# Moving the tap sums of an FFN/attention kernel to other places, with four buffers

### Which function is being tuned?

```python
q = _causal_conv1d(_causal_conv1d(q, qc1_w, qc1_b, N_HEADS), qc2_w, qc2_b, 1)   # 3 taps, 1024 x 1024
```

### What does the change do?

The jobs get other places. Four are done in the B/C stage (five before); their first two loads now wait for the input `x`, and all of them are loaded into the two early buffers. Nine (4 to 12) are done in the first FFN, from its thirteenth tile on, and three (13 to 15) after the three `w_lo` of the first QKV tiles, in the norm. No job stands between later `w_lo`. The late jobs have four buffers: the two of before and two more, `taps_first`, that lie over `qp`. ScalarE and GpSimd wait for all stores of `mixed` before they write to attention's tensors, ScalarE at the start of `att_act` (before: at the third unit of v) and GpSimd before it zeroes the pads.

```diff
         m.rq = sb("rq", [P, MQ, NC, 2], scope=scope)
         m.k_mean = sb("k_mean", [P, T], scope=scope)
         with ExitStack() as inner:
+            with ExitStack() as late:
+                m.taps_first = sb("taps_first", [P, 2, TAPS, 512], scope=late)
             m.qp = sb("qp", [P, MQ, 2, T + 2], F32R, inner)
             m.qph, m.qpl = m.qp[:, :, 0, :], m.qp[:, :, 1, :]
             m.v_0 = sb("v_0", [P, 2 * V_COLS], F32R, inner)
@@ -340,8 +342,8 @@
                 s.n_ready, s.n_clamped, s.t_sin, s.q_final, s.tr_mm, s.pv_mm, s.o_lo, s.stored]
     s.el_loaded = [ctx.enter_context(nc.semaphore(f"el_loaded{i}")) for i in range(2)]
     s.ec_loaded = [ctx.enter_context(nc.semaphore(f"ec_loaded{i}")) for i in range(4)]
-    s.mixed_stored = [ctx.enter_context(nc.semaphore(f"mixed_stored{i}")) for i in range(2)]
-    s.taps_loaded = [ctx.enter_context(nc.semaphore(f"taps_loaded{i}")) for i in range(2)]
+    s.mixed_stored = [ctx.enter_context(nc.semaphore(f"mixed_stored{i}")) for i in range(4)]
+    s.taps_loaded = [ctx.enter_context(nc.semaphore(f"taps_loaded{i}")) for i in range(4)]
     s.q_loaded = [ctx.enter_context(nc.semaphore(f"q_loaded{i}")) for i in range(QRING)]
     s.w_loaded = [ctx.enter_context(nc.semaphore(f"w_loaded{i}")) for i in range(RAW)]
     return s
@@ -435,44 +437,44 @@
 
 
 N_MIX = 16
-MIX_EARLY = 5
+MIX_EARLY = 4
 
 
 def mix_buffer(m, job):
-    return (m.taps_early if job < MIX_EARLY else m.taps_late)[:, job % 2, :, :]
+    return (m.taps_early if job < MIX_EARLY else m.taps_late if job % 4 < 2 else m.taps_first)[:, job % 2, :, :]
 
 
 def mix_load(sp, m, s, job):
 
-    if job >= 2:
-        sp.wait_ge(s.mixed_stored[job % 2], job // 2 * 32)
-    if job == MIX_EARLY:
+    if job in (2, 3):
+        sp.wait_ge(s.mixed_stored[job - 2], 32)
+    elif job >= 4:
+        sp.wait_ge(s.mixed_stored[job % 4], job // 4 * 32)
         sp.wait_ge(s.st_back, KX)
     mt, kh = divmod(job, 2)
     for tap in range(TAPS):
-        sp.dma_start(mix_buffer(m, job)[:, tap, :], m.A["wf"][WF_C2 + mt * 6 + tap * 2 + kh]).then_inc(s.taps_loaded[job % 2], 16)
+        sp.dma_start(mix_buffer(m, job)[:, tap, :], m.A["wf"][WF_C2 + mt * 6 + tap * 2 + kh]).then_inc(s.taps_loaded[job % 4], 16)
 
 
 def mix_store(sp, m, s, job):
 
     mt, kh = divmod(job, 2)
     sp.wait_ge(s.mixed_ready, (job + 1) * TAPS)
-    sp.dma_start(m.mixed[mt * 4 + kh], mix_buffer(m, job)[:, 2, :]).then_inc(s.mixed_stored[job % 2], 16)
-    sp.dma_start(m.mixed[mt * 4 + 2 + kh], mix_buffer(m, job)[:, 1, :]).then_inc(s.mixed_stored[job % 2], 16)
-
-
-def mix_next(sp, m, s, job):
-
-    mix_store(sp, m, s, job)
-    if 1 <= job and job + 1 not in (MIX_EARLY, MIX_EARLY + 1, N_MIX):
-        mix_load(sp, m, s, job + 1)
+    sp.dma_start(m.mixed[mt * 4 + kh], mix_buffer(m, job)[:, 2, :]).then_inc(s.mixed_stored[job % 4], 16)
+    sp.dma_start(m.mixed[mt * 4 + 2 + kh], mix_buffer(m, job)[:, 1, :]).then_inc(s.mixed_stored[job % 4], 16)
+
+
+def mix_steps(sp, m, s, place):
+
+    for what, job in place:
+        (mix_load if what == "load" else mix_store)(sp, m, s, job)
 
 
 def mix(pool, m, s, job, part):
 
     g = mix_buffer(m, job)
     if part == 0:
-        pool.wait_ge(s.taps_loaded[job % 2], (job // 2 + 1) * TAPS * 16)
+        pool.wait_ge(s.taps_loaded[job % 4], (job // 4 + 1) * TAPS * 16)
         ins = pool.tensor_tensor(g[:, 0, :], g[:, 0, :], g[:, 2, :], ALU.add)
     elif part == 1:
         pool.wait_ge(s.mixed_ready, job * TAPS + 1)
@@ -489,12 +491,16 @@
             mix(pool, m, s, job, part)
 
 
-MIX_IN_BC = {8: (0, 1), 12: (2,), 17: (3,), 21: (4,)}
-MIX_IN_FFN = {9: 5, 15: 6, 21: 7, 27: 8, 33: 9, 39: 10}
-MIX_IN_QKV = {1: 11, 3: 12, 5: 13, 7: 14, 9: 15}
-
-
-MIX_AT = {i: (job, part) for job, at in ((2, (0, 1, 2)), (3, (6, 7, 9)), (4, (13, 14, 15))) for part, i in enumerate(at)}
+MIX_IN_BC = {RAW - 1: (("load", 0), ("load", 1)), 8: (("store", 0), ("load", 2), ("store", 1), ("load", 3)),
+             14: (("store", 2),), 18: (("store", 3),)}
+MIX_IN_FFN = {12: (("load", 4), ("load", 5)), 17: (("load", 6),), 22: (("load", 7),),
+              27: (("store", 4), ("load", 8)), 32: (("store", 5), ("load", 9)), 37: (("store", 6), ("load", 10)),
+              41: (("store", 7), ("load", 11))}
+MIX_IN_QKV = {1: (("store", 8), ("load", 12)), 3: (("store", 9), ("load", 13)),
+              5: (("store", 10), ("load", 14), ("store", 11), ("load", 15)) + tuple(("store", job) for job in range(12, 16))}
+
+
+MIX_AT = {i: (job, part) for job, at in ((2, (0, 1, 2)), (3, (6, 7, 9))) for part, i in enumerate(at)}
 
 
 def load_tile(sp, m, s, at, n, src):
@@ -1965,6 +1971,8 @@
 def att_act(act, m, s, b):
     at = At(act, b)
     row = number(act, b * NF)
+    for i in range(4):
+        act.wait_ge(s.mixed_stored[i], N_MIX // 4 * 32)
     for i in range(N_QKV):
         act.wait_ge(s.qkv_scaled, b * N_QKV + (i + 1))
         bank = m.ps[:, i % 4, :]
@@ -1981,9 +1989,6 @@
 
         act.wait_ge(s.v_dve, b * MQ + (t + 1))
         act.wait_ge(s.v_pool, b * MQ + (t + 1))
-        if t == 2:
-            for i in range(2):
-                act.wait_ge(s.mixed_stored[i], N_MIX // 2 * 32)
         act.activation(v_all(m, t, 0), v_full(m, t), ACT.Copy).then_inc(s.v_hi, 1)
 
     for i in range(N_C1):
@@ -2278,6 +2283,8 @@
     at = At(pool, b)
     pool.wait_ge(s.ln_mm, (b + 1) * 4)
     pool.sem_inc(s.pads_free, 1)
+    for i in range(4):
+        pool.wait_ge(s.mixed_stored[i], N_MIX // 4 * 32)
     pool.memset(m.qp[:, :, :, 0:PAD].bitcast(F32), 0.0).then_inc(s.pads_zeroed, 1)
     pool.memset(m.q1[:, :, 0:PAD], 0.0).then_inc(s.pads_zeroed, 1)
     for x in (m.kph, m.kpl, m.k1h, m.k1l):
@@ -2285,8 +2292,6 @@
     pool.memset(m.vT[:, :, 0:1], 0.0).then_inc(s.pads_zeroed, 1)
     for k in range(RING, N_QKV + N_C1 + N_KC2):
         make_lo(pool, m, s, at, A_QKV + k)
-        if k in (4, 6, 8):
-            mix_all(pool, m, s, b, (11 + k // 2,))
         t = k - N_QKV - MK - RING
         if 0 <= t < MQ:
 
@@ -2322,9 +2327,9 @@
     for k in range(before_c2):
         load_tile(sp, m, s, at, A_QKV + k, m.A["wf"][N_MAMBA + k])
         if b == 0 and k in MIX_IN_QKV:
-            mix_next(sp, m, s, MIX_IN_QKV[k])
-    for i in range(2):
-        sp.wait_ge(s.mixed_stored[i], N_MIX // 2 * 32)
+            mix_steps(sp, m, s, MIX_IN_QKV[k])
+    for i in range(4):
+        sp.wait_ge(s.mixed_stored[i], N_MIX // 4 * 32)
     for k in range(N_C2):
         load_tile(sp, m, s, at, A_C2 + k, c2_source(m, k))
     for k in range(N_WO):
@@ -2338,13 +2343,12 @@
         at = At(sp, b)
         for n in range(FIRST):
             load_tile(sp, m, s, at, n, m.A["wf"][n])
-            if b == 0 and n == RAW - 1:
-                for job in range(2):
-                    mix_load(sp, m, s, job)
-            for job in MIX_IN_BC.get(n, ()) if b == 0 else ():
-                mix_next(sp, m, s, job)
-        for i in range(2):
-            sp.wait_ge(s.mixed_stored[i], (MIX_EARLY + 1 - i) // 2 * 32)
+            if b == 0 and n in MIX_IN_BC:
+                if n == RAW - 1:
+                    sp.wait_ge(s.x_loaded, 16)
+                mix_steps(sp, m, s, MIX_IN_BC[n])
+        for i in range(MIX_EARLY):
+            sp.wait_ge(s.mixed_stored[i], 32)
         sp.wait_ge(s.decay_stored, (b + 1) * 32)
         scan_loads(sp, m, s, b)
         ffn_loads(sp, m, s, b, at, 0)
@@ -2362,11 +2366,8 @@
     for k in range(N_FFN):
         n = base + k
         load_tile(sp, m, s, at, n, m.A["wi1"][k] if kind else source(m, n))
-        if kind == 0 and b == 0 and k == 3:
-            for job in (MIX_EARLY, MIX_EARLY + 1):
-                mix_load(sp, m, s, job)
         if kind == 0 and b == 0 and k in MIX_IN_FFN:
-            mix_next(sp, m, s, MIX_IN_FFN[k])
+            mix_steps(sp, m, s, MIX_IN_FFN[k])
         if kind == 1 and k >= QRING and not down_tile(n) and scaled_number(n) >= QRING:
             load_scales(sp, m, s, at, scaled_number(n))
 
@@ -2405,10 +2406,10 @@
                     make_lo(pool, m, s, at, n)
                 bc_pool(pool, m, s, b)
                 scan_pool(pool, m, s, b)
-                mix_all(pool, m, s, b, range(MIX_EARLY, 12))
+                mix_all(pool, m, s, b, range(MIX_EARLY, 13))
                 for k in range(RING):
                     make_lo(pool, m, s, at, A_QKV + k)
-                mix_all(pool, m, s, b, (12,))
+                mix_all(pool, m, s, b, range(13, N_MIX))
                 att_pool(pool, m, s, b)
                 ffn_pool(pool, m, s, b)
```

### What did one profiled run look like?

How to read it: one execution, slowest core, us unless ns; L and a number is a source line. 1 busy time by engine, 2 the same in 40 slices (tenths; PEclk the granted TensorE clock), 3 DMA queues, 4 the chain that set the end, 5 groups by cost and what they waited for, 6 DMA issues and landing times.

```text
span 2730.9 us, 43697 instructions
## 1 busy us (share of the span) xinstructions
PE 2578.0 (94%) x15718; PEld 2084.1 (76%) x15718; DVE 2073.3 (76%) x3156; ACT 1486.1 (54%) x3030; POOL 1539.5 (56%) x1116
## 2 busy tenths in 40 slices
PE   6899999999997978999999999999999998999998
PEld 4688888888886656967867888888888876788686
DVE  4799999999994338454787999999999944654547
ACT  5555555555554434465465555555555554444833
POOL 5566666666663445854344666666666611566532
PEclk9999999999999989999999999999999999999999
DMA  4444444444443643521534444444444433344043
GB/s 167 144 151 151 151 151 151 151 151 151 151 145 129 206 142 101 155 86 43 179 111 136 152 145 143 144 158 147 146 151 151 148 116 100 93 129 142 2 147 119
DMA packets 175893, 371.07 MB, mean 136 GB/s; under 512 B 21056, under 2 KB 22848, under 8 KB 175168
## 3 DMA queue, kind: packets, MB, share of 16 engines
q1 hardware_dynamic: 168768, 357.64, 39.5%
q10 hardware_dynamic: 6912, 10.64, 1.1%
HBM read 356.80 MB, written 11.40 MB: 135 GB/s over the span
## 4 chain that ended last, share of the span: by engine, by line
PE 76%; DVE 15%; ACT 4%; issue 3%; POOL 1%; DMA 1%; SPq 0%; ACTq 0%; DVEq 0%
PE ps L356 12%; PE ps L358 12%; PE ps L357 12%; PE ps L1109 4%; PE ps L1131 4%; PE ps L1133 4%; PE ps L1132 4%; PE ps L1521 4%; PE ps L1522 3%; PE ps L1097 3%; PE ps L1114 3%; PE ps L1085 2%; DVE ps L1309 2%; DVE qf L2125 2%; DVE s_tok L1363 2%
## 5 line engine op out<-in xcount | busy, mean ns | idle before, releaser
L536 POOL TENSOR_TENSOR w_lo<-raw,w_hi 128x512 fp32r<-128x512 f32 x612 | 905.3, 1489 | 431.5 <-ACT w_hi L529 420.1
L529 ACT ACTIVATE w_hi<-raw 128x512 fp32r<-128x512 f32 (+1 forms) x724 | 452.6, 627 | 465.8 <-PE ps L1133 188.3
L356 PE MATMUL ps<-xl,w_hi 128*128 128x512 f32 x1472 | 599.3, 407 | 29.1 <-POOL w_lo L536 17.1
L358 PE MATMUL ps<-xh,w_hi 128*128 128x512 f32 x1472 | 578.7, 393 | 0.0
L357 PE MATMUL ps<-xh,w_lo 128*128 128x512 f32 x1472 | 577.6, 392 | 0.0
L1309 DVE TENSOR_TENSOR_SCAN ps<-eL,ident 128x512 f32<-128x512 f32 x256 | 458.1, 1790 | 5.3 <-DMA eL<-step_decay 4.8
L1218 ACT ACTIVATE Xd<-Xk,to_end 128x64 f32<-128x64 f32 x768 | 222.0, 338 | 356.0 <-DVE Xk L1301 356.0
L1421 POOL TENSOR_TENSOR yacc<-yacc,ysq 128x512 f32<-128x512 f32 x112 | 145.1, 1296 | 432.8 <-ACT ysq L1237 432.8
L356 PEld LDWEIGHTS ps<-xl,w_hi 128*128 128x128 f32 x1472 | 279.0, 190 | 95.1 <-issue 13.4
L358 PEld LDWEIGHTS ps<-xh,w_hi 128*128 128x128 f32 x1472 | 278.7, 189 | 62.2
L357 PEld LDWEIGHTS ps<-xh,w_lo 128*128 128x128 f32 x1472 | 279.8, 190 | 56.1 <-issue 2.7
(11 more groups left out here) (249 smaller groups left out, 5136.4 us busy)
## 6 DMA issues: line engine op xcount, KB each, us to landing
raw<-in_wf SPq DMA_DIRECT2D x548, 256.0 KB, 4.1
eL<-step_decay SPq DMA_DIRECT2D x128, 512.0 KB, 4.0
eC<-chunk_decay SPq DMA_DIRECT2D x128, 384.0 KB, 4.3
raw<-in_wi SPq DMA_DIRECT2D x168, 256.0 KB, 2.7
raw<-mixed SPq DMA_DIRECT2D x64, 256.0 KB, 2.6
q_scale<-in_q_scales SPq DMA_DIRECT2D x56, 256.0 KB, 3.5
taps_late<-in_wf SPq DMA_DIRECT2D x33, 256.0 KB, 3.5
mixed<-taps_late SPq DMA_DIRECT2D x22, 256.0 KB, 2.6
```

The source lines that it names most:

```text
L356: pe.matmul(out, hi, xlo, start=first, stop=False)
L358: return pe.matmul(out, hi, xhi, start=False, stop=last)
L529: act.activation(m.w_hi[:, n % RING, :], src, ACT.Copy).then_inc(s.hi_ready, 1)
L536: pool.tensor_tensor(m.w_lo[:, n % RING, :], src, m.w_hi[:, n % RING, :].bitcast(F32), ALU.subtract).then_inc(s.lo_ready, 1)
```

### How long did it take before?

| what | value |
|---|---|
| time, median of 3 runs (lowest to highest) | 2733.45 us (2733.28 to 2733.61) |
| profiled execution: time, span | 2732.7 us, 2730.9 us |
| TensorE busy | 2578.0 us, 94% of the span |
| VectorE, ScalarE, GpSimd busy | 2073.3, 1486.1, 1539.5 us |
| mean granted TensorE clock | 0.978 |
| moved by DMA | 371.07 MB, 136 GB/s over the span |
| late tap jobs (11): GpSimd operations | first start 863.7 us, last start 1001.7 us, about 1.29 us each |
| late tap jobs: GpSimd idle before the first operation, waiting for the loads | 57.0 us, 6 times |
| TensorE waiting for the first input, at the start | 14.0 us |
| 128x512 addition on VectorE in the norm, GpSimd idle (at 947.39 us) | 0.69 us |
| DMA rate at 880 to 900 us and at 10 to 20 us | 272 GB/s and 348 GB/s |

### Faster or slower?

The edit saved 0.76% of the run time.

The changed kernel takes 2713.11 us (median of 4 runs, 2710.72 to 2714.07), against 2733.36 us for the kernel before on the same chip. The ratio is 0.9924, 95% interval 0.9907 to 0.9942: 20.25 us are gained. The profiled execution spans 2710.8 us, against 2730.9 us before, a difference of 20.1 us, so the two traces can account for it.

The account below looks back on a forecast made before the run. TensorE bounds the kernel on the whole, but not where the late tap jobs lie. 11.4 + 17.5 - 4 + 2 = 27 us, taken from 2733.5 us, gives 2706.5 us, range 2699 to 2717 us.

Parts of the forecast that it names:

- 11.4 us gained at the start of the first FFN: First FFN, b = 0: weight tiles come late behind tap loads; none before the thirteenth tile now, all 11.4 us gained.
- 17.5 us gained in QKV: FFN's last hidden tile to first squares of q: with three jobs gone from between the `w_lo`, 17.5 us gained.
- 2 us gained from an earlier input: Program start: without six 256 KB tap tiles beside it, the input should land some 2 us earlier than 9.25 us.
- 4 us lost in the norm: Norm, now with three jobs: four more VectorE additions of the chain stretched while GpSimd adds, 4 us lost.
- strongest way to the other side: FFN and norm: SyncE stands before stores, weight tiles starve TensorE, first QKV evictions held; 2743 us, chance of slower 0.04.
- the fifth early job: B/C stage: the job that left it was not on the chain; no gain counted for it.

### Why the time fell by 20 us and not by 27

The prediction added four terms: 11.4 us gained at the start of the first FFN, 17.5 us gained in QKV, 2 us gained from an earlier input and 4 us lost in the norm. That made 27 us and 2706.5 us, with a range of 2699 to 2717 us. Measured were 2713.11 us, 20.25 us less than before, so the direction was right and the time lies in the range. By place, 10.9, 2.4, 7.7 and -0.8 us came. The main cause of the gain is the start of the FFN, 10.9 us. The main cause of the shortfall of 7 us is the order of stores and loads in SyncE's queue: it cost 13.9 us, which came back when the stores alone were moved ahead. That the time still lies in the range is partly luck: 15.1 us too much in QKV was offset by 5.7 us too little before the scan and 3.2 us too large a price for the norm. Without these two errors the time would have been about 2722 us.

**The start of the first FFN: right.** The prediction counted 11.4 us for weight tiles no longer held behind tap loads that wait for the scan's transposes. The stretch fell from 83.4 to 72.5 us, 10.9 us, beside 71.8 us in row b = 1, which makes no sums. The longest wait of TensorE there shows where it came from; the kernel before, then the changed one (us in total, times, longest):

```profile
PE ps L1521 <- DVE hl L1669: 12.0, 2, 11.6
PE ps L1527 <- DVE hl L1675: 1.3, 2, 0.8
```

No run put these loads back alone. The seven jobs whose sums ran in this stretch hardly slowed it, 0.7 us against row b = 1; nine were meant to.

**QKV: the step that failed.** The prediction counted all 17.5 us that row b = 0 took longer than row b = 1 there as gained once no job stands between the `w_lo` of QKV. 2.4 us came. In GpSimd's program the sums had left that place, but their stores and loads stood in SyncE's order as four pairs, each a store and right behind it the load that reuses its buffer. The load waits until the store has landed, 4 to 7 us, with the next pair behind it. So the last two sums ran from 950.3 and 957.8 us, after the norm's reciprocal had begun at 948.5 us; the last was ready at 961.8 us and its store landed near 965 us. ScalarE stood 16.4 us before that store, since one pair of tap buffers lies on the tensor it has to write. With the stores alone moved some tiles ahead of the loads, the kernel took 2699.24 us, 13.9 us less, and the stretch 42.4 us, against 42.5 us in row b = 1, which makes no sums. With the last four jobs left out altogether it took 2698.50 us, and the stretch 42.5 us. So the main cause of the shortfall is the order of stores and loads, and neither the work of the jobs nor their place in the norm. The hold needs a second thing, that ScalarE now waits for all stores ahead of the first eviction of QKV; what that costs by itself was not tested. The prediction saw the mechanism, as its strongest way to the other side, but put it at nothing in the sum.

The hold itself is 12.1 us of the 14.4 us still lost there (16.8 us from the reciprocal to the first rounded weight tile, against 4.7 us). The other 2.2 us lie behind it: from the first `w_lo` to the squares the changed kernel takes 39.3 us and the one with the stores moved 37.1 us. TensorE's granted clock shows what differs. The windows are, in us, PE, PEld, DVE, ACT and POOL busy, granted clock, DMA share and GB/s, for the changed kernel

```profile
953.00:965.00 12.00, 0.92 (x5) 0.42 (x3) 0.23 (x1) 0.13 (x1) 5.23 (x9) 0.73 0.81 262
965.00:973.00 8.00, 5.61 (x15) 4.43 (x16) 2.22 (x4) 3.00 (x6) 3.89 (x8) 0.55 0.59 167
```

and for the kernel with the stores moved

```profile
953.00:961.00 8.00, 6.66 (x30) 5.19 (x29) 4.12 (x7) 4.25 (x8) 4.06 (x11) 1.00 0.69 209
```

After 12 us in which TensorE was busy for 0.92 us, its clock is near the lower level, 1.2 GHz, and the first eleven products take 0.43 us each; without that idle time the clock stays at 2.4 GHz and they take 0.23 us. Eleven products, 0.20 us each, make the 2.2 us.

**The norm: mis-sized.** The prediction priced three jobs in the norm at 4 us: four more VectorE operations of its chain were to be stretched as one addition was that took 1.63 us beside GpSimd instead of 0.69 us. The norm grew by 0.8 us, from 26.2 to 27.0 us; it took 27.8 us with the stores moved, and 25.8 us in row b = 1, without a job. Beside that addition (at 949.79 us of the kernel before) GpSimd was not making a tap sum but the remainders of the first QKV tiles, which every row has to make:

```profile
947.57 4.99 POOL L536 TENSOR_TENSOR w_lo<-raw,w_hi 128x512 fp32r<-128x512 f32 x3 [11.28 <-ACT w_hi L529]
```

Four of the eight operations of this kind in the norm (`gt` and `sT`) took 1.63 us or more in the kernel before already, and four did with the stores moved, so the four that the prediction added did not come. In the changed kernel only one of them was stretched (1.50 us). There TensorE waited for a remainder instead, which in GpSimd's order stands behind the late sums of job 12 (us in total, times, longest):

```profile
PE ps L605 <- POOL w_lo L542: 3.9, 1, 3.9
```

With the stores moved, the sums of the three jobs began at 934.4 us, when seven of these eight operations had begun, and met mostly those behind them. VectorE's lines between 935 and 949 us of that kernel, where GpSimd is busy nearly throughout (count, then busy us and mean ns):

```profile
L619 DVE TENSOR_TENSOR xl<-xn,xh 128x512 fp32r<-128x512 f32 x4 | 5.4, 1348 | 0.8 <-ACT xh L614 0.6
L583 DVE TENSOR_TENSOR xn<-sT,ps 128x512 f32<-128x512 f32 x4 | 2.6, 680 | 2.2 <-PE ps L667 2.2
L1698 DVE TENSOR_TENSOR gt<-gg,sT 128x512 f32<-128x512 f32 x1 | 1.7, 1747 | 0.0
L1700 DVE TENSOR_TENSOR sT<-gt,fx 128x512 f32<-128x512 f32 x1 | 1.6, 1635 | 0.0
```

The centring `xn`, which leads to the squares and the reciprocal, has one input in PSUM and keeps its 0.68 us. The remainders `xl`, with both inputs in SBUF, take 1.35 us, against 0.69 us in the kernel without the last four jobs, where GpSimd is idle then. They are not on the chain to the reciprocal, which began 10.4 us after the first centring, against 9.6 us in that other kernel. The Trainium skill says the same in *SBUF — State Buffer*, section "Who interferes with whom": a VectorE instruction with two SBUF inputs contends with a GpSimd instruction that reads SBUF, and one with at most one SBUF input, outside the two-port performance modes, does not. By that rule, the trace agrees: 1348 ns against 680 ns.

**Before the scan: too small.** The prediction gave 2 us to the earlier input, which no longer shares the DMA with six tap tiles, and said that the fifth early job, which left the B/C stage, was not on the chain; 7.7 us came. The input is about that size: without the wait for it before the tap loads, the first projection and the end of the scan lay 1.7 us later. But the fifth job was on the chain, through SyncE: its store was issued and landed ahead of the first decay rows, which left at 104.1 us before and at 92.6 us after. With that job put back alone, its store and the decay rows are on the chain again and the end of the scan lies 5.1 us later. The two make 6.8 of the 7.7 us; the rest was not taken apart. TensorE does not show this wait as one for a tap job: it waits for ScalarE and VectorE, which wait for the decay rows.

### What carries over to other kernels?

In a queue that issues in order, as SyncE's does here, a store followed at once by the load that reuses its buffer costs the whole landing time, here 4 to 7 us each time. Four buffers in place of two did not prevent it, because each load still waited for the store issued just before it; moving the stores a few weight tiles ahead did. When work is moved off a stage, follow its transfers to the last one that somebody waits for, and not only the arithmetic. A row or pass without the work, where there is one, gives what a stretch could take, not what it will take.

### What did the hardware show that was not expected?

In the changed kernel the landing of a 256 KB store took 2.5 us with only its sibling store issued shortly ahead of it (at 962.16 us), 4.4 us behind three tap loads (947.22 us), and 5.8 to 6.7 us behind tap loads and two weight tiles (931.06 and 921.62 us). The median over such stores, 2.6 us on the page of the kernel before, hides that. The Trainium skill, *DMA: Bandwidth & Descriptors*, section "Queues, rings and completion order", says that a transfer's semaphore increment lands only after every earlier write from the same DMA engine. That would account for it, but no run here isolates it.
